# Order of an attention pass: weight parts ahead of the second LayerNorm, placement behind the residual sums, denominators first, list 0 a pass sooner

**Profiler page.** How to read it: one execution, slowest core, us unless ns; L and a number is a source line. 1 busy time by engine, 2 the same in 40 slices (tenths; PEclk the granted TensorE clock), 3 DMA queues, 4 the chain that set the end, 5 groups by cost and what they waited for, 6 DMA issues and landing times.

```text
span 762.2 us, 15256 instructions
## 1 busy us (share of the span) xinstructions
PE 602.9 (79%) x4631; PEld 420.9 (55%) x4631; DVE 522.2 (69%) x1924; ACT 419.8 (55%) x1004; POOL 465.0 (61%) x400
## 2 busy tenths in 40 slices
PE   5888785877879657775769999999999999999200
PEld 3455553455555544453547677777777767777100
DVE  3889896988989866653536666666666666666163
ACT  2543634353443414564547777787777778888200
POOL 3232347677575757753515777877887777888500
PEclk9999998998889657997879999999999999999655
DMA  9736374673836628899746877878887887987699
GB/s 303 247 112 167 101 211 128 213 206 131 256 104 209 199 94 254 296 321 315 237 130 128 141 139 141 143 136 139 143 142 134 143 142 134 141 143 115 125 413 392
DMA packets 122450, 140.39 MB, mean 184 GB/s; under 512 B 22338, under 2 KB 111714, under 8 KB 122338
## 3 DMA queue, kind: packets, MB, share of 16 engines
q1 hardware_dynamic: 89808, 97.28, 42.7%
q0 software_dynamic: 29040, 38.68, 28.7%
q10 hardware_dynamic: 3522, 3.44, 1.3%
HBM read 74.74 MB, written 64.89 MB: 183 GB/s over the span
## 4 chain that ended last, share of the span: by engine, by line
PE 54%; DVE 22%; DMA 7%; ACT 5%; SPq 4%; issue 4%; POOL 3%; POOLq 0%; ACTq 0%; DVEq 0%
PE psD L1184 12%; PE psK L1151 12%; PE psQ L1151 11%; PE psT L1123 6%; DMA arena<-in_L_attn_x_dram 3%; DVE stats L786 2%; SPq L510 2%; DVE arena L809 2%; DMA acc_scratch<-arena 2%; DMA W<-acc_scratch 2%; DVE W L836 2%; PE psT L1171 2%; PE psV L1171 2%; PE psT L1073 2%; DVE W L820 1%
## 5 line engine op out<-in xcount | busy, mean ns | idle before, releaser
L651 POOL DMA_INDIRECT acc_scratch<-arena x159 | 248.6, 1564 | 83.6 <-issue 40.1
L588 POOL DMA_INDIRECT xlist_scratch<-list_row,dest x128 | 130.0, 1016 | 71.5 <-DMA list_row<-xrow_scratch 35.6
L1184 PE MATMUL psD<-W,arena 128*128 (+1 forms) x955 | 138.1, 276 | 1.0 <-DVE arena L992 0.9
L996 DVE COPY arena<-psT 128x512 f16<-128x512 f16 x191 | 80.9, 424 | 78.4 <-PE psT L1123 77.9
L1151 PE MATMUL psQ<-W,arena 128*128 (+1 forms) x570 | 111.0, 332 | 16.9 <-DVE arena L996 16.7
L1151 PE MATMUL psK<-W,arena 128*128 (+1 forms) x576 | 112.8, 333 | 12.3 <-DVE arena L996 12.1
L1184 PEld LDWEIGHTS psD<-W,arena 128*128 128x128 f16 x955 | 86.6, 99 | 8.8 <-DVE arena L992 1.1
L682 ACT ACTIVATE arena<-arena 128x192 f16<-128x192 f32 x191 | 69.2, 363 | 30.8 <-DVE arena L1020 19.9
L1151 PEld LDWEIGHTS psQ<-W,arena 128*128 128x128 f16 x570 | 50.9, 99 | 52.1 <-DVE arena L996 18.7
L1123 PE MATMUL psT<-ident,arena 128*128 128x128 f16 x764 | 75.5, 222 | 3.3 <-issue 3.0
L1151 PEld LDWEIGHTS psK<-W,arena 128*128 128x128 f16 x576 | 51.5, 99 | 48.1 <-DVE arena L996 14.0
(11 more groups left out here) (157 smaller groups left out, 1112.9 us busy)
## 6 DMA issues: line engine op xcount, KB each, us to landing
arena<-xlist_scratch SPq DMA_DIRECT2D x159, 136.0 KB
W<-acc_scratch SPq DMA_DIRECT2D x24, 512.0 KB, 12.8
acc_scratch<-arena SPq DMA_DIRECT2D x16, 512.0 KB, 4.7
arena<-in_w_late_dram SPq DMA_DIRECT2D x9, 640.0 KB, 5.4
arena<-in_L_attn_x_dram SPq DMA_DIRECT2D x10, 512.0 KB, 5.3
xlist_scratch<-arena SPq DMA_DIRECT2D x33, 136.0 KB
arena<-in_L_ffn_down_w_dram SPq DMA_DIRECT2D x23, 192.0 KB
list_row<-xrow_scratch SPq DMA_DIRECT2D x32, 136.0 KB, 4.9
```

Source lines behind the costliest of these rows:

```text
L588: nc.gpsimd.indirect_dma_start(xlist[:, :], bass.IndirectOffsetOnAxis(ap=dest[:, n:n + 1], axis=0), list_row[j % LISTS][:, :], None).then_ ...
L651: nc.gpsimd.indirect_dma_start(acc[t % ACCS][:, :], bass.IndirectOffsetOnAxis(ap=token[:, (t - NT) % DEEP:(t - NT) % DEEP + 1], axis=0), y ...
L996: nc.vector.tensor_copy(xT[t % 2].rearrange("p s c t -> p (s c t)"), psX[t % 2]).then_inc(xT_done, 1)
L1184: last = nc.tensor.matmul(psY[u], aT[u][0:height, part], weights(t - 2, GUW + q * H, H, height), start=(n == 0), stop=(n == len(parts) - 1))
```

**Old kernel.**

| | before |
|---|---|
| median of three executions | 760.53 us (759.74 to 761.5) |
| the profiled execution's time | 764.01 us |
| its span in the trace | 762.2 us |
| busy: PE / DVE / ACT / POOL | 602.9 / 522.2 / 419.8 / 465.0 us |

**Task.**

```python
x = L0_attn_x                                   # (8, 512, 256) f32
x = x + attn(layernorm(x))                      # linear attention with decay, 16 heads of 16
x = x + ffn(layernorm(x))                       # 32 experts, top 4, plus a shared expert

# attn: qkv = x @ w_qkv; q, k = elu(q)+1, elu(k)+1
#   running_kv   = scan over t of  s = decay * s + k * v
#   running_ksum = scan over t of  s = decay * s + k
#   den = clip(sum over the head of q * running_ksum, 1e-6)
#   out = (q * running_kv / den) @ w_out
# ffn: logits = x @ router_w.T + router_b; top 4, softmax * 1.8
#   routed = sum over the 4 experts of weight * (silu(x @ gate.T) * (x @ up.T)) @ down.T
#   shared = the same form with one shared expert
```

**Change tried.** Five things are reordered, with no arithmetic changed. SyncE loads list 0 in pass 2 behind the residual load, not at the start of pass 3. `place` is cut in two: `rank_picks` stays where `place` was, the rest comes behind the residual sums. VectorE takes weight parts 0 to 2 ahead of the second LayerNorm's normalization, not part 0 alone. TensorE makes the denominators ahead of the first K projection. The transposes of the next xn wait for each bank apart, not for both at the start.

```diff
@@ SyncE, step
-                if b == 3:
-                    load_list(0)
                 if b >= 3:
                     for j in tiles_listed(b)[1:3]:
                         load_list(j)
...
                     sp.dma_start(x1_sb, xv[b]).then_inc(residual_loaded, 16)
+                if b == 2:
+                    load_list(0)
@@ VectorE, step
                 if st.past:
-                    place(b - 2)
+                    rank_picks(b - 2)
                 if st.before:
                     for h in range(2):
...
                         nc.vector.tensor_tensor(x1_sb[:, 2 * h:2 * h + 2], psD[:, h, :].rearrange("p (j h) -> p j h", h=H),
                                                 x1_sb[:, 2 * h:2 * h + 2], ALU.add).then_inc(x1_done, 1)
+                if st.past:
+                    place(b - 2)
+                if st.before:
                     dve.wait_ge(x1_done, 2 * b)
                     norm_stats(1, x1_sb, b - 1)
...
                 if st.now:
-                    prep_out(b, 0)
+                    for n in range(3):
+                        prep_out(b, n)
                 if st.before:
                     dve.wait_ge(x1_stored, 16 * b)
                     norm(1, xn2, x1_sb, b - 1, xn2_ready)
                 if st.now:
-                    for n in range(1, 6):
+                    for n in range(3, 6):
                         prep_out(b, n)
@@ VectorE
-            def place(b):
+            def rank_picks(b):
                 v = nc.vector
                 dve.wait_ge(rank_ready, b + 1)
...
                 v.tensor_reduce(rank[:, :], ranked.rearrange("p (n e) -> p n e", e=E), AX.X, ALU.add).then_inc(rank_done, 1)
+
+            def place(b):
+                v = nc.vector
                 dve.wait_ge(rank_done, b + 1)
...
                 if t == 0:
+                    rank_picks(NB - 1)
                     place(NB - 1)
@@ TensorE
-            def xn_in(b):
+            def xn_in(b, st=None):
                 pe.wait_ge(xn_ready, TS * b + TS)
                 for c in range(HC):
+                    if st:
+                        wait_bank(pe, "xn", c, st)
                     for j in range(TS):
...
             def step(st):
                 b = st.b
+                if st.before:
+                    den(b)
                 if st.now:
                     pe.wait_ge(xnT_ready, HC * b + HC)
                     project(psK, st, 0, 1, k_acted, k_ready)
-                if st.before:
-                    den(b)
-                if st.now:
                     project(psQ, st, 0, 0, q_acted, q_ready)
...
                 if st.after:
-                    for c in range(HC):
-                        wait_bank(pe, "xn", c, st)
-                    xn_in(b + 1)
+                    xn_in(b + 1, st)
```

**Predicted.** VectorE was taken to bound the attention passes, so only shortening its order or its waits counts. Gains of 5 + 4.5 + 0.5 less 3 gave 7 us, hence 753.5 us, range 747.5 to 758.5.

**Effect.** Slower: a run takes 0.85% more time than it did.

| | before | after |
|---|---|---|
| median, 15 executions each, same chip | 761.5 us | 769.35 us |
| ratio after to before | | 1.0085, 95% interval 1.0057 to 1.0113 |
| the profiled execution: span | 762.2 us | 768.7 us |
| mean granted TensorE clock of that execution | 0.902 | 0.869 |
| busy PE / DVE | 602.9 / 522.2 us | 630.1 / 512.9 us |

The change made the kernel slower.

The account below looks back on a forecast made before the run.

Parts of the forecast that it names:

- the charge for putting the denominators first: Attention passes: K's projection now lies behind the denominators, so turned denominators come 1.7 us later; 3 us charged.
- the 2 us that VectorE had in hand: In most passes VectorE has 2 us before it needs the turned denominators; 0.4 us in one, none in the first such.
- the strongest way to a slower kernel: Late K projection at half clock every pass, VectorE waits 2 us in six passes, reordering gives nothing: 763 us; slower 0.06.
- the gains: Time saved in attention passes: 5 us from weight parts, 4.5 us from list 0 loaded sooner, 0.5 us from placement.
- The weight order: Weight parts 0 to 2 before normalization let TensorE turn xn during it; 0.7 us for each of seven passes, 5 us.
- The first list: First pass listing rows: list 0 loaded a pass sooner removes VectorE's 3.10 us square-root wait and 1.4 us stalled normalizing: 4.5 us.
- the placement: Placement behind the residual sums only reorders VectorE's work: 0.5 us gained.

**Why the prediction was wrong.**

The main cause. The kernel became slower (761.5 to 769.35 us) because the denominators were put ahead of the first K projection on TensorE, where they ran at half of the full granted clock. In the changed kernel the clock fell some 6 us before the denominators in passes 2 to 7, among the router's small matmuls (for pass 5 at 164.7 us, soon after a wait of 2.00 us), and it stayed at half for some 14 us a pass. The denominators (3.55 us where they took 1.92) and the K projection (3.76 us where it took 1.88) ran at that clock on the path that VectorE waits for; from the logits to the turned denominators it took 10.7 us where it had taken 5.9 us in pass 5. With K put back ahead of the denominators, and nothing else undone, the clock fell at the same work (163.3 us), but was full again after some 7 us, within K, and the denominators took 1.85 us.

Four measurements stand behind this. Denominators first alone, in the old kernel, gave 768.6 us against 762.5; there the clock fell, in six of the passes 1 to 7, before the denominators or at the end of the wait for the logits, in which TensorE had done K before. The changed kernel with this part alone undone took 761.8 us. The changed kernel with unused matmuls in TensorE's waits, its order kept, took 756.6 us. The same kind of matmuls in the old kernel changed nothing (ratio 1.0004).

Two steps of the prediction failed. From 753.5 us on 760.5 to a ratio of 1.0085 the forecast is off by some 13.5 us; by the ratios about 5.5 us of it are the first step and 8 us the second.

The first is the charge for putting the denominators first, 3 us. It cost 6 us in the old kernel (ratio 1.0079), and 8.6 us in the changed one (from 0.9972 to 1.0085). I had the turned denominators come 1.7 us later, by a K projection at full clock, and set that against the 2 us that VectorE had in hand, as if the durations of the old trace would hold in the new order. VectorE's waits for denominators and their turning rose by 20.7 us in sum, and the part of the passes from logits to attention became 25.4 us longer. The half clock did stand in my prediction, as the strongest way to a slower kernel, which had a chance of 0.06; but there only K met it, and I had the denominators themselves at full clock even then. Its price, 763 us, does not follow from its own terms: 2 us of waiting in six passes with nothing gained would have been some 772 us.

The second is the gains, which I had summed to 10 us. All parts but the denominators together, in the changed kernel with K first again, were worth 2 us (ratio 0.9972, 0.9928 to 1.0016), so that even without the first mistake the kernel would hardly have been faster.

The weight order, 5 us expected, is the term that failed there. Its direct effect came out as described (the transposes of xn run under the normalization, ScalarE's copy keeps part 3 back by 2.0 us), but alone it gave no measurable gain, ratio 1.0039 (0.9989 to 1.0089), and a cost of its own is not excluded. The part of the passes ahead of the logits became 5.5 us shorter, the part behind them 11.8 us longer: a K projection partly at half clock in four passes (2.63 to 3.08 us), a wait of 6.8 us for the load of the next x, which in the old order had been 0.8 us, and an output projection for which VectorE waited 5.4 us (4.0 us before).

The first list, 4.5 us expected: right in mechanism and, as far as profiles show, in size. GpSimd's wait of 8.36 us became 0.20 us, VectorE's wait for the square root was gone, and the part of that pass from the residual to the logits, 23.5 us before, was 17.2 us in the changed kernel with K first again, while it stayed at 22.4 and 22.6 us in the two kernels that had one other part alone. It was not timed by itself. For the placement, 0.5 us, no run isolates anything. The list and the placement together are what the kernel with K first again (0.9972) has beyond the one with the weight order alone (1.0039); the difference, some 5 us, is what I had given them, but the two intervals overlap.

All parts but the denominators together, with the clock held by unused matmuls, are worth 3.5 us (ratio 0.9953, 0.9923 to 0.9983) where I had summed 10.

What stays open: how much of those missing 6.5 us the load of x takes, how much the later output projection and how much the unused matmuls themselves; no run moved that load. Nor does a run show why the weight order lets the clock fall among the router's matmuls; the traces show only that it falls there.

**What to carry to other kernels.**

A matmul that seems to stand in the way of a latency-bound chain may be what has TensorE at full clock when the chain needs it: before moving work out of a wait, ask what TensorE does in that wait afterwards, read the granted clock ahead of it, and cost what follows at half clock. When an engine's durations differ between passes of the same trace (1.88 and 3.64 us for one projection), find out what precedes the longer ones before using the shorter ones in a sum. And a stretch that is shortened is worth only what the next wait behind it, here the load of the next x, lets through.

**What the runs showed of the hardware.**

The half-clock time moves about: putting the denominators first, alone, lengthened the part of the passes from logits to attention by 20.3 us and shortened the part from the residual to the logits, which it did not touch, by 10.5 us; the transposes of xn there ran at full clock in four of the passes 2 to 6 (1.06 to 1.07 us), before in none of them (1.35 to 1.94 us).

The order of two pieces of work set how long the half clock lasted: with the denominators (16 matmuls of 8 columns) first, some 14 us a pass in the changed kernel, with K (512 columns) first, some 7 us in the passes where it fell at the same work.

VectorE's scan of 512 columns (L831) took 1.21 us alone, 1.88 us when a GpSimd product was under way at its start, and 2.54 us in the changed kernel, where the product began just behind the scan. Timeline after:

```profile
167.87 2.54 DVE L831 TENSOR_TENSOR_SCAN W<-decay,W 128x512 f32<-128x512 f32 x1
168.05 1.27 POOL L568 TENSOR_TENSOR W<-W 128x512 f32<-128x512 f32 x1
```

and before:

```profile
162.55 1.26 POOL L568 TENSOR_TENSOR W<-W 128x512 f32<-128x512 f32 x1 [1.94 <-DVE W L820]
163.01 1.88 DVE L831 TENSOR_TENSOR_SCAN W<-decay,W 128x512 f32<-128x512 f32 x1
```

The excess, 1.33 and 0.67 us, is close to the time in which the two overlap, 1.27 and 0.80 us: in these rows the scan seems to stand still while the product runs, also where the scan had started first. Not all work of GpSimd did this: under 1.12 us of an indirect DMA the same scan took 1.21 us as alone (114.61 us before). This was read from the traces only.
